# A fused attention and feed-forward layer: groups of side work dealt anew, and the first feed-forward chunk placed around the last output projection

## The edit

The list FILL is reordered (b groups stand singly among q, k and v, and t groups before w0), the norms hang on other groups, and portions shares out what is left instead of holding a running goal, counts an absent group as at most 2 ticks, and ends a pair of steps after a one-tick group where a chunk has more than four key tiles. In the last chunk (g = 7) the four t groups transpose z2 of feed-forward chunk 0 instead of an attention input. The separate stretch of b and w groups after the last values is gone: the feed-forward blocks of chunk 0 begin directly, and TAIL puts those groups behind blocks 0 to 12, TAIL_DVE and TAIL_ACT the norms behind blocks 4 to 18. Buffers are laid out anew for it and the weight loads are issued in other portions.

```diff
-FILL = [(x[:-1], int(x[-1])) for x in """q4 q5 q6 q7 k4 nq1 b0 b1 k5 b2 b3 k6 b4 b5 k7 b6 b7 v4 nk1 w0 w1
-v5 v6 s1 v7 t0 t1 t2 t3 w2 w3 q0 q1 q2 q3 w4 w5 k0 nq0 k1 k2 k3 w6 w7 v0 nk0 v1 v2 s0 v3""".split()]
+FILL = [(x[:-1], int(x[-1])) for x in """q4 q5 q6 q7 b0 k4 nq1 k5 b1 k6 b2 k7 b3 v4 nk1 v5 s1 v6 b4 v7 b5
+t0 b6 t1 b7 t2 t3 w0 w1 q0 q1 w2 w3 q2 q3 k0 w4 w5 nq0 k1 k2 k3 w6 w7 v0 nk0 v1 v2 s0 v3""".split()]
 TICKS = {"q": 8, "k": 8, "v": 8, "w": 8, "b": 1, "nq": 1, "nk": 1, "t": 4, "s": 1}
 
 
-LN1_STAT = {("w", 3): (2, 0), ("k", 1): (2, 1), ("q", 5): (1, 2), ("b", 7): (1, 3)}
-LN1_R = {("q", 0): (2, 0), ("k", 2): (2, 1), ("q", 6): (1, 2), ("v", 4): (1, 3)}
-LN1_Z = {("q", 1): (2, 0), ("k", 3): (2, 1), ("q", 7): (1, 2), ("nk", 1): (1, 3)}
-LN3_A = {("v", 5): 0, ("q", 0): 1, ("k", 0): 2, ("w", 7): 3}
-LN3_R = {("v", 5): 0, ("q", 1): 1, ("nq", 0): 2, ("w", 7): 3}
-LN3_X = {("v", 7): 0, ("q", 2): 1, ("k", 1): 2, ("v", 0): 3}
-LN2_S0 = {("t", 0): 0, ("q", 3): 1, ("k", 2): 2, ("v", 1): 3}
-LN2_S1 = {("t", 1): 0, ("w", 4): 1, ("k", 3): 2, ("v", 2): 3}
-LN2_R = {("t", 2): 0, ("w", 5): 1, ("w", 6): 2, ("s", 0): 3}
-LN2_Z = {("t", 3): 0, ("k", 0): 1, ("w", 7): 2, ("v", 3): 3}
+LN1_STAT = {("q", 3): (2, 0), ("k", 3): (2, 1), ("q", 5): (1, 2), ("k", 6): (1, 3)}
+LN1_R = {("k", 0): (2, 0), ("w", 6): (2, 1), ("q", 6): (1, 2), ("k", 7): (1, 3)}
+LN1_Z = {("w", 4): (2, 0), ("w", 7): (2, 1), ("q", 7): (1, 2), ("v", 4): (1, 3)}
+LN3_A = {("q", 0): 0, ("q", 2): 1, ("nq", 0): 2, ("v", 0): 3}
+LN3_R = {("q", 0): 0, ("q", 2): 1, ("nq", 0): 2, ("v", 0): 3}
+LN3_X = {("q", 1): 0, ("q", 3): 1, ("k", 1): 2, ("v", 1): 3}
+LN2_S0 = {("w", 2): 0, ("k", 0): 1, ("k", 2): 2, ("v", 2): 3}
+LN2_S1 = {("w", 3): 0, ("w", 4): 1, ("k", 3): 2, ("s", 0): 3}
+LN2_R = {("w", 3): 0, ("w", 4): 1, ("k", 3): 2, ("s", 0): 3}
+LN2_Z = {("q", 2): 0, ("w", 5): 1, ("w", 6): 2, ("v", 3): 3}
...
+TAIL = {0: "b0 b1", 1: "b2 b3 b4", 2: "b5 b6 b7", 3: "w0 w1", 6: "w2 w3", 9: "w4 w5", 12: "w6 w7"}
+TAIL_DVE = {0: "b0 b1", 1: "b2 b3 b4", 2: "b5 b6 b7", 3: "w0 w1", 4: "a0", 6: "x0 w2 w3", 7: "s0 a1",
+            9: "z0 x1 w4 w5", 10: "s1 a2", 12: "z1 x2 w6 w7", 13: "s2 a3", 15: "z2 x3", 16: "s3", 18: "z3"}
+TAIL_ACT = {5: "f0", 8: "g0 f1", 11: "g1 f2", 14: "g2 f3", 17: "g3"}
...
+def order(g):
+
+    if g != NCH - 1:
+        return FILL
+    rest = [x for x in FILL if x[0] != "t"]
+    at = {j: [("t", i)] for i, j in enumerate((("b", 5), ("w", 0), ("w", 2), ("w", 4)))}
+    return [y for x in rest for y in [x] + at.get(x, [])]
+
+
+def ticks(g, kind, i):
+
+    return TICKS[kind] if here(g, kind, i) else min(2, TICKS[kind])
+
+
 def portions(g):
 
-    items = [(k, i, TICKS[k]) for k, i in FILL]
+
+
+    items = [(k, i, ticks(g, k, i)) for k, i in order(g)]
     if g < 0 or g >= NCH:
         return [[(k, i, 0, n) for k, i, n in items]]
     steps = [width(g, tau)[0] + 100 for _ in range(8) for tau in range(ntiles(g))]
-    total, every = sum(n for _, _, n in items), sum(steps)
-    out, done, at, pos, before = [], 0, 0, 0, 0
+    left, every = sum(n for _, _, n in items), sum(steps)
+    out, at, pos = [], 0, 0
     for m in range(0, len(steps), 2):
-        done += steps[m] + steps[m + 1]
-        goal = -(-total * done // every)
+        room = -(-left * (steps[m] + steps[m + 1]) // every)
+        every -= steps[m] + steps[m + 1]
         duo = []
-        while at < len(items) and goal > before + pos:
+        while at < len(items) and room > 0:
             k, i, n = items[at]
-            take = min(n - pos, goal - before - pos)
+            take = min(n - pos, room)
             duo.append((k, i, pos, pos + take))
-            pos += take
+            pos, room, left = pos + take, room - take, left - take
             if pos == n:
-                at, pos, before = at + 1, 0, before + n
+                at, pos = at + 1, 0
+                if n == 1 and every > 0 and ntiles(g) > 4:
+                    break
         out.append(duo)
...
 def build_program():
...
-    hb = at("hb", [128, NHC, 512], BF16, 147456)
-    z2t = [at("z2t%d" % i, [128, 8, 512], BF16, 172032 + 8192 * i) for i in range(2)]
-    xf = [at("xf%d" % i, [128, D], F32, 188416 + 4096 * i) for i in range(3)]
-    sg = [at("sg%d" % i, [128, 512], F32, 200704 + 2048 * i) for i in range(2)]
-    zi = [at("zi%d" % i, [128, D], BF16, 204800 + 2048 * i) for i in range(2)]
+    hspots = ([147456 + 1024 * i for i in range(8)] + [202752 + 1024 * i for i in range(8)]
+              + [163840 + 1024 * i for i in range(8)])
+    hb = [at("hb%d" % i, [128, 512], BF16, hspots[i]) for i in range(NHC)]
+    z2t = [at("z2t0", [128, 8, 512], BF16, 176128), at("z2t1", [128, 8, 512], BF16, 155648)]
+    sg = [at("sg%d" % i, [128, 512], F32, 211968 + 2048 * i) for i in range(2)]
+    zi = [at("zi%d" % i, [128, D], BF16, 172032 + 2048 * i) for i in range(2)]
...
                 elif kind == "t":
-                    if lo == 0:
+                    if lo == 0 and g == NCH - 1:
+                        pe.wait_ge(d_zi[i % 2], n("zi%d" % (i % 2), 16))
+                    elif lo == 0:
                         pe.wait_ge(S.zd, 4 * (g + 1) + i + 1)
                     tb = bank[:].bitcast(BF16)
+                    src = zi[i % 2][:] if g == NCH - 1 else zb[:, i, :]
                     for dc in range(2 * lo, 2 * hi):
...
                 elif (pr, tau) == (4, 0):
-                    all_emptied(GROUP_NO[g, "v", 7])
+                    all_emptied(GROUP_NO[g, "s", 1])
...
+                if (pr, tau) == (4, 4 * (g % 4)):
+                    all_emptied(GROUP_NO[g, "v", 7])
...
             for t in range(NSTEP - 2, NSTEP):
                 values(t)
-            for kind, i, lo, hi in PORTIONS[NCH][0]:
-                fill(NCH, kind, i, lo, hi)
...
-            for i in range(4):
-                turn(0, i)
             for c in range(NCH):
-                pe.wait_ge(S.tev, 4 * (c + 1))
+                if c == 0:
+                    all_emptied(GROUP_NO[NCH - 1, "t", 3])
+                else:
+                    pe.wait_ge(S.tev, 4 * c)
                 for hc in range(NHC):
...
                     last.then_inc(S.umm, 1)
+                    if c == 0:
+                        for kind, i in named(TAIL.get(hc, "")):
+                            fill(NCH, kind, i, 0, TICKS[kind])
...
-            for kind, i in ended(NCH, 0):
-                after(NCH, kind, i)
+            def tail(kind, i):
+                t = 4 * (NCH - 1) + i
+                if kind in ("b", "w"):
+                    evac(NCH, kind, i)
+                elif kind == "a":
+                    ln3_a(t)
+                elif kind == "x":
+                    ln3_x(t)
+                elif kind == "s":
+                    ln2_s(t, 0)
+                    ln2_s(t, 1)
+                elif kind == "z":
+                    ln2_z(t)
...
-                        v.wait_ge(S.z2d, 4 * NCH)
-                    v.tensor_tensor(hb[:, hc, :], sg[hc % 2][:], ubank[hc % 2],
+                    v.tensor_tensor(hb[hc][:], sg[hc % 2][:], ubank[hc % 2],
                                     ALU.mult).then_inc(S.hm, 1)
+                    if c == 0:
+                        for kind, i in named(TAIL_DVE.get(hc, "")):
+                            tail(kind, i)
                 for j in range(8):
                     t, half = divmod(j, 2)
...
-            a.wait_ge(S.z2d, 4 * NCH)
-            for k in range(3):
-                a.wait_ge(d_x1s[k], 16 * len(range(k, 4 * NCH, 3)))
-            for i in range(4):
-                turned(0, i)
...
+                    if c == 0:
+                        for kind, i in named(TAIL_ACT.get(hc, "")):
+                            if kind == "f":
+                                r3_of(4 * (NCH - 1) + i)
+                            else:
+                                r2_of(4 * (NCH - 1) + i)
...
+            FREES = {("q", 7): (12, 16), ("k", 7): (16, 20), ("v", 7): (20, 28)}
             for g in range(-1, NCH):
                 if g == 7:
                     g_.wait_ge(S.fmm, GROUP_NO[6, "v", 3])
...
                 for m in range(len(PORTIONS[g])):
                     for kind, i in ended(g, m):
                         after(g, kind, i)
-                        if g == 7 and (kind, i) == ("v", 7):
-                            g_.wait_ge(S.fmm, GROUP_NO[7, "v", 7])
-                            for b in range(12, 28):
+                        if g == 7 and (kind, i) in FREES:
+                            g_.wait_ge(S.fmm, GROUP_NO[g, kind, i])
+                            for b in range(*FREES[kind, i]):
                                 ffn_weight(b)
                     if g == 7 and m == 2 * ntiles(7):
                         g_.wait_ge(S.av, first_step(7) + 4 * ntiles(7))
-                        for b in range(28, 44):
+                        for b in range(28, 46):
+                            ffn_weight(b)
+                    if g == 7 and m == 3 * ntiles(7):
```

(138 more changed lines are left out.)

38 lines of the change are left out of this document (6 added, 32 removed).

## The computation

```python
def _layernorm(x, axis=-1, eps=1e-5): ...            # no scale, no shift
# x: (16, 2048, 1024) float32; 16 heads of 64; hidden 3072, weights int32
z = _layernorm(x)
q, k, v = z @ Wq, z @ Wk, z @ Wv                      # per head
attn = softmax(causal(q @ k.T / sqrt(64)))
y = z + concat_heads(attn @ v) @ Wo
y = layernorm(y, eps=1e-3) * gamma + beta
x = x + y
z = _layernorm(x)
x = x + (silu(z @ wg.T) * (z @ wu.T)) @ wd.T          # wg, wu, wd = int / 127
```

## The kernel as it stood

| | before |
|---|---|
| median of 3 runs | 2197.48 us (2196.49 to 2199.64) |
| profiled execution | 2194.59 us |
| its slowest core's span | 2193.0 us (cores 2184.9 to 2193.0) |
| granted TensorE clock by core | 0.978 to 0.983 |
| TensorE busy | 1988.0 us (91%) |
| ScalarE, VectorE, GpSimd busy | 857.8, 782.0, 281.7 us |
| TensorE's share of the chain that ended last | 80% |

### Its profile

The page is one execution under the profiler, slowest core; times in us unless marked ns, Lnnn a source line. Parts: engine busy times, 40 slices in busy tenths (PEclk is TensorE's granted clock), DMA queues, the critical chain, the costliest instruction groups (busy, mean ns, idle before and its releaser), DMA issues.

```text
span 2193.0 us, 37125 instructions; the slowest of 8 cores (2184.9 to 2193.0 us)
## 1 busy us (share of the span) xinstructions
PE 1988.0 (91%) x13344; PEld 910.2 (42%) x13344; DVE 782.0 (36%) x1328; ACT 857.8 (39%) x1199; POOL 281.7 (13%) x270
## 2 busy tenths in 40 slices
PE   4989889899888989998747999999999999999999
PEld 2444334343343434333313444444444444444444
DVE  3336546455585755533471112111111111111121
ACT  1556667777545666678802111011111111111110
POOL 5222213112131211224140000000000000000000
PEclk8999999999999999999967999999999999999999
DMA  9601201111121210145692020200102020110201
GB/s 191 116 20 55 83 27 62 49 35 54 49 88 59 70 57 26 59 73 103 143 185 75 1 96 1 72 25 35 63 1 96 1 73 25 37 60 1 92 1 48
DMA packets 48127, 131.80 MB, mean 60 GB/s; under 512 B 5328, under 2 KB 5584, under 8 KB 47952
## 3 DMA queue, kind: packets, MB, share of 16 engines
q1 hardware_dynamic: 32688, 101.80, 13.4%
q0 software_dynamic: 15264, 27.62, 8.2%
HBM read 115.07 MB, written 41.94 MB: 72 GB/s over the span
## 4 chain that ended last, share of the span: by engine, by line
PE 80%; issue 6%; ACT 5%; DVE 5%; DMA 3%; POOL 1%; ACTq 0%; DVEq 0%; SPq 0%; POOLq 0%
PE p L352 17%; PE s L499 15%; PE s L505 15%; PE p L517 15%; PE s L429 6%; PE p L450 5%; PE p L455 4%; ACT pb L788 3%; DMA wv_s<-wv 1%; ACT vb L744 1%; POOL xr L858 1%; DVE small L530 1%; PE p L485 1%; DMA z<-z2b 1%; DVE pb L686 1%
## 5 line engine op out<-in xcount | busy, mean ns | idle before, releaser
L788 ACT ACTIVATE pb<-s,small 128x1024 bf16<-128x1024 f32 (+3 forms) x640 | 594.1, 982 | 276.8 <-PE s L429 276.0
L499 PE MATMUL s<-z2t,fw 128*128 128x512 bf16 x1536 | 364.5, 380 | 11.0 <-ACT z2t L799 11.0
L505 PE MATMUL s<-z2t,fw 128*128 128x512 bf16 x1536 | 363.5, 380 | 0.0
L517 PE MATMUL p<-fw,hb 128*128 128x512 bf16 x1536 | 336.3, 379 | 0.0
L703 DVE TENSOR_TENSOR hb<-sg,s 128x512 bf16<-128x512 f32 x192 | 131.9, 687 | 566.9 <-PE s L505 566.9
L814 ACT ACTIVATE sg<-s 128x512 f32<-128x512 f32 x192 | 114.6, 597 | 541.0 <-PE s L499 541.0
L450 PE MATMUL p<-pb,vb 128*64 128x512 bf16 (+3 forms) x1280 | 227.4, 353 | 24.0 <-DVE pb L686 12.6
L499 PEld LDWEIGHTS s<-z2t,fw 128*128 128x128 bf16 x1536 | 150.0, 98 | 192.6 <-issue 13.9
L505 PEld LDWEIGHTS s<-z2t,fw 128*128 128x128 bf16 x1536 | 150.5, 98 | 182.0 <-issue 1.4
L455 PE MATMUL p<-pb,cb_s 128*64 128x512 bf16 (+3 forms) x1280 | 222.6, 351 | 0.0
L517 PEld LDWEIGHTS p<-fw,hb 128*128 128x128 bf16 x1536 | 149.5, 98 | 176.2
(11 more groups left out here) (62 smaller groups left out, 1320.3 us busy)
## 6 DMA issues: line engine op xcount, KB each, us to landing
xr<-x SPq DMA_DIRECT2D x35, 512.0 KB, 4.3
x<-xr SPq DMA_DIRECT2D x32, 512.0 KB, 3.4
xf<-x SPq DMA_DIRECT2D x32, 512.0 KB, 3.3
o<-xf SPq DMA_DIRECT2D x32, 512.0 KB, 2.6
xin<-x SPq DMA_DIRECT2D x29, 512.0 KB, 3.3
z<-z2b SPq DMA_DIRECT2D x32, 256.0 KB, 2.3
zi<-z SPq DMA_DIRECT2D x32, 256.0 KB, 3.6
fw<-wg POOLq DMA_DIRECT2D x24, 256.0 KB, 17.1
```

The lines of the kernel that those rows point to most:

```text
L499: last = pe.matmul(gbank[hc % 2], wg[hc][:, 128 * dc:128 * dc + 128], z2t[c % 2][:, dc, :], start=(dc == 0), stop=(dc == 7))
L505: last = pe.matmul(ubank[hc % 2], wu[hc][:, 128 * dc:128 * dc + 128], z2t[c % 2][:, dc, :], start=(dc == 0), stop=(dc == 7))
L517: last = pe.matmul(dbank[j % 2][:], hb[:, hc, 128 * t:128 * t + 128], wd[hc][:, 512 * half:512 * half + 512], start=(hc == 0), stop=(hc == ...
L788: a.activation(pb[step % NPB][:, :, 0:w], spair[step % 2][:, :, 0:w], ACT.Exp, bias=bias[g % 2][:, pr:pr + 1], scale=0.125).then_inc(S.ex, 1)
```

## Expected

At the handover from attention to feed-forward, the prediction took a serial chain, not TensorE, as the bound. It summed 57 - 2 + 3 to about 58 us of gain, forecasting 2139 us with a range of 2127 to 2157 us.

## Measured

The kernel now needs 3.0% less time.

| | before | after |
|---|---|---|
| median | 2198.56 us (4 runs, 2196.49 to 2200.31) | 2133.19 us (4 runs, 2133.05 to 2134.76) |
| profiled execution | 2194.59 us | 2133.14 us |
| its slowest core's span | 2193.0 us | 2131.5 us |
| granted TensorE clock by core | 0.978 to 0.983 | 0.990 to 0.994 |
| TensorE busy | 1988.0 us (91%) | 1981.6 us (93%) |

The ratio is 0.9704, with a 95% interval of 0.9693 to 0.9716: 65 us faster. The timed runs of before lie 2 to 6 us above its profiled one and those of after don't, so the two traces show only 61.5 us of it.

What follows compares the result with a forecast made beforehand.

Steps and rivals of the forecast that it cites:

- The large term: From attention's last values into feed-forward: taking the serial chain off chunk 0's path gains 57 us.
- The small ones: Stalls on VectorE cost perhaps 2 us, the last attention chunk gains about 3, earlier chunks come out near zero.
- The 81 us become about 24: From last values to first feed-forward block's end: one block, b and w matmuls and bank waits remain, gaining 57 us.
- 2 us of stalls: Among the first feed-forward blocks: TensorE loses perhaps 2 us waiting for VectorE.
- the 55 forecast: At the handover from attention to feed-forward: the gain of 57 us less 2 us of stalls.
- The 3 us of waits in the b groups: In the b groups after attention: some 3 us remain for banks that wait on VectorE.
- I expect no large stall: Over the first 18 feed-forward blocks: VectorE keeps up with the spread norms, costing TensorE perhaps 2 us.
- the 70% estimated for a stretch of 80 us: Over 18 feed-forward blocks with the w groups, about 80 us: VectorE is near 70% loaded.
- So they are hidden: In the last attention chunk: the moved transposes fit into TensorE's 12.7 us of waits for exponentials.
- The more even dealing gains 3 us in the last chunk: In the last attention chunk: more even dealing fills some more of TensorE's idle time, about 3 us.
- 12.7 us of waits for exponentials: In the last attention chunk before the change: TensorE's idle time, taken as room for transposes and dealing.
- Near zero, within 8 us either way: In the earlier attention chunks: the new order comes out near zero, within 8 us either way.

Runs made afterwards that it cites:

- a first form: Against the changed kernel: old dealing back, new handover kept, last chunk's z2 transposes behind v7 (two), w2 and w3; 2147.3 us, ratio 0.9767.

## Afterwards

### Why the prediction was right

It forecast 2139 us with a range of 2127 to 2157, and 58 us of gain; the kernel takes 2133.19 us, 65 us less (ratio 0.9704, 0.9693 to 0.9716). The large term, the handover, came out by its mechanism. The small ones came out by luck: for attention it forecast 3 us of gain in the last chunk and none elsewhere, and the 3.2 us measured are 5 us lost in the last chunk against 7 to 8 us won in the earlier ones.

**The cause of the gain is the handover.** After attention's last values TensorE had stood through a chain of output projection, norms, store, reload and transposes that only the last chunk's rows need, while feed-forward chunk 0 needed none of it. With the handover alone changed, and the old dealing of groups kept, the kernel took 2144.04 us, 55 us less than before; in a first form, in which a transpose waited 4.8 us for its rows in the last attention chunk, 2147.3 us, 51 us less. With the dealing alone it took 2192.55 us, 6 us less.

**"The 81 us become about 24", less 2 us of stalls: right.** The 81 us reach from the last values to the end of the first feed-forward gate product, and what was to be left is the first block and the bare matmuls of the b and w groups. From attention's last row sum to the start of block 13, the first one after the last w group, it took 123.1 us before and 65.8 us after, 57.3 us less, against the 55 forecast. The part after block 13 is 976.9 us in both. The 3 us of waits in the b groups were 2.0 us in the trace. With all b and w groups put ahead of the first block the kernel took 2146.71 us, 14 us more: of the 57.3 us about 45 are the work behind the w groups, and 12 are the spreading among blocks.

**"I expect no large stall" of VectorE: right.** In that stretch TensorE waited 2.0 us in all. VectorE was busy 35.3 of 65.9 us, 54%, not the 70% estimated for a stretch of 80 us: much of the norms of the last two token tiles comes behind block 13, and one operation was shorter than in the old stretch: the one that subtracts the mean and multiplies by gamma took 1.26 to 1.28 us instead of 2.00 to 2.37.

**"So they are hidden" for the transposes: right for the larger part.** With the transposes moved behind the last values the last attention chunk was 1.6 us shorter and the time 4 us longer. In the old dealing they were dearer: there the last chunk took 162.7 us with them and 157.9 us without.

**The more even dealing gains 3 us in the last chunk: wrong.** This step failed. It took TensorE's 12.7 us of waits for exponentials as room to fill. The chunk grew from 157.9 to 163.1 us, and it was 162.6 us with the dealing alone, with no transposes in it. The light count of absent groups isn't the cause: with absent groups counted in full again in this chunk it took 167.9 us and the kernel 2138.98 us. The idle time was there to be used at first: the chunk's first four pairs of heads took 76.2 us instead of 82.8. It was lost again in the sixth and seventh, which took 11 us more between them. Two things changed in the traces. ScalarE, busy 128 us of this chunk, mostly with exponentials, stood 6.5 us waiting for VectorE's norm sums with the dealing alone (5.7 in the kernel after), 0.3 before; and VectorE's work stands closer together, 13 us of it in each of the two long pairs instead of 9.5 and 5.9, with TensorE's granted clock at 0.96 and 0.84 there instead of 1.00. No run moved either alone, so the cause of these 5 us stays open.

**"Near zero, within 8 us either way" for the earlier chunks: right.** Chunks 1, 2, 5 and 6 became 3.7, 3.0, 3.7 and 2.6 us shorter, chunk 4 became 5.1 us longer, the other two 0.5 and 0.8 us longer: 7 us less in all, near the edge of the 8 us. The prediction gave no reason for its "near zero". The gains go with bank waits that vanished: the b groups' 17.7 us behind k groups, and 12.7 of the 21.0 us for emptied v banks; as waits for exponentials grew by 16.6 us meanwhile, this is a reading of the traces and not a measured share.

The rest of the difference between 58 and 65 us, about 4 us, lies between timed and profiled runs of the kernel before: its timed runs were 2196.49 to 2200.31 us, its profiled one 2194.59. No trace shows where those went.

### What to carry to other kernels

At a border between two phases, ask of each item in the chain what the first tile of the next phase needs of it. Here it needed nothing, and cutting the dependence gave 45 us; interleaving the leftover with the new phase's blocks gave 12 more: TensorE's waits in the stretch fell from 9 to 2 us, and its clock was low for 3 us behind the last values instead of 21. When work is dealt into an engine's idle time, look at the engine that is the limit there and at what the dealt groups bring with them: in the last chunk TensorE seemed to have 12.7 us of room, and the chunk grew by 5 us while ScalarE stood waiting for norm sums of VectorE.

### What the runs showed of the hardware

TensorE's clock fell at pauses of under 2 us. In the kernel after, at the end of attention, waits of 0.61, 0.18, 0.51 and 1.76 us came within 5 us, and the matmuls behind them took longer: two of 512 columns 0.64 us where they had taken 0.38 to 0.41, the gate product's eight 3.40 us, and the next eight 1.89 us. The granted clock was 0.50 from 1085.0 to 1091.7 us, which is 1.2 GHz, and 1.00 from 1091.9 us, which is 2.4 GHz. With the groups ahead of block 0 the clock was at its lower level for about 21 us behind the last values, in the kernel after for 3 us, and in the one before for 58 us, more than half of them with TensorE idle. The Trainium skill, "TensorE: Matmul & The Clock Gate", Part 1, says that the clock gate knows only these two levels; every clock record of these eight traces agrees.

The operation on yb, 128x1024 float32, took 2.37 us on VectorE where GpSimd's addition of bet (2.35 us) ran at the same time, and 1.28 us where it didn't. The first fence is VectorE and GpSimd of the kernel before, in which the two overlap:

```profile
1108.46 2.35 POOL L858 TENSOR_TENSOR xr<-xr,bet 128x1024 f32<-128x1024 f32 x1 [3.34 <-DVE yb L591]
1109.53 2.37 DVE L628 SCALAR_TENSOR_TENSOR yb<-yb,small,gam 128x1024 f32<-128x1024 f32 x1
```

The second is the kernel after, in which they don't:

```profile
1113.54 2.35 POOL L923 TENSOR_TENSOR xr<-xr,bet 128x1024 f32<-128x1024 f32 x1 [17.31 <-DVE yb L633]
1116.80 1.28 DVE L664 SCALAR_TENSOR_TENSOR yb<-yb,small,gam 128x1024 f32<-128x1024 f32 x1
```

The Trainium skill, "GPSIMD Engine Reference", 1. Specifications, says that the two engines share their SBUF interfaces and contend when a VectorE instruction has two SBUF inputs; these rows agree: the operation with two such inputs (yb and gam) took 1.1 us more, about as long as it overlapped the addition, while that kept its 2.35 us. Over the whole trace of the kernel before, 13 of the 32 operations of this kind overlapped such an addition by 0.9 to 1.3 us and took 2.00 to 2.37 us. In the two traces, the one that started later paid: where this operation met GpSimd's product sqb (128x512 bf16), it took 1.99 us beside a product of 1.04 us that had started first, and 1.28 us where it started first itself and the product took 1.95 us. So placing the last norms between blocks also made VectorE quicker there: none of its four operations of this kind met an addition, all four had before.

Mixing norms into feed-forward makes ScalarE change its function table, since the blocks use Silu and the norms Ln and Exp. ScalarE's groups of the kernel after, from 1088.7 to 1154.6 us:

```profile
L873 ACT ACT_TABLE_LOAD x4 | 5.1, 1283 | 3.8 <-PE s L537 3.8
L786 ACT ACT_TABLE_LOAD x3 | 3.8, 1283 | 0.1
```

Seven loads of 1.28 us, 8.9 us in all, and TensorE waited for none of them: its only waits in this stretch are the 2.0 us for VectorE's an. ScalarE was busy 20.2 of the 65.9 us.
